# Order of a values group and the side products inside the odd gaps of a fused attention and FFN kernel

**Profiler page.** The page is one execution under the profiler, slowest core; times in us unless marked ns, Lnnn a source line. Parts: engine busy times, 40 slices in busy tenths (PEclk is TensorE's granted clock), DMA queues, the critical chain, the costliest instruction groups (busy, mean ns, idle before and its releaser), DMA issues.

```text
span 2334.2 us, 47370 instructions
## 1 busy us (share of the span) xinstructions
PE 2219.5 (95%) x20782; PEld 928.9 (40%) x20782; DVE 899.6 (39%) x1761; ACT 2006.0 (86%) x2160; POOL 96.3 (4%) x91
## 2 busy tenths in 40 slices
PE   6889999999999999999999999999999999999997
PEld 3333433443444344343444434434434333333344
DVE  4223334334443524435234343334333432423435
ACT  2679889998998998989989888988989999998882
POOL 0000000000000000000000000000000000000000
PEclk9899999999999999999999999999999999999998
DMA  4622425215141512315142231411413031310110
GB/s 127 169 75 76 91 67 117 68 45 145 49 100 36 127 40 74 89 32 118 45 94 64 50 97 45 100 64 36 103 49 73 20 80 47 49 46 17 47 47 20
DMA packets 154834, 165.67 MB, mean 71 GB/s; under 512 B 79248, under 2 KB 105232, under 8 KB 151728
## 3 DMA queue, kind: packets, MB, share of 16 engines
q1 hardware_dynamic: 152512, 162.31, 27.6%
q10 hardware_dynamic: 2096, 0.14, 0.1%
HBM read 86.45 MB, written 75.89 MB: 70 GB/s over the span
## 4 chain that ended last, share of the span: by engine, by line
PE 76%; ACT 16%; DVE 4%; DMA 1%; SPq 1%; issue 1%; ACTq 0%; DVEq 0%
PE ps_pv L681 33%; PE ps_scores L664 21%; PE ps_step L709 18%; ACT probs L987 15%; PE ps_scores L699 1%; ACT weight L1047 1%; PE ps_scores L694 1%; DVE den_all L1402 1%; SPq L498 1%; DMA q_parts<-parts 0%; DVE o_raw L1293 0%; DMA mu<-mu_k 0%; DMA v_kept<-v_rows 0%; ACTq L982 0%; DVE mixed_r L1276 0%
## 5 line engine op out<-in xcount | busy, mean ns | idle before, releaser
L987 ACT ACTIVATE probs<-ps_scores 128x1024 f32<-128x1024 f32 x2048 | 1937.4, 1032 | 225.0 <-PE ps_scores L664 224.4
L681 PE MATMUL ps_pv<-probs,vals 128*32 128x512 f32 x8192 | 1085.7, 609 | 11.9 <-DVE o_raw L1293 8.8
L664 PE MATMUL ps_scores<-q_aug,k_aug 49*128 49x512 f32 x4096 | 712.1, 438 | 51.9 <-ACT probs L987 36.0
L664 PEld LDWEIGHTS ps_scores<-q_aug,k_aug 49*128 49x128 f32 x4096 | 337.0, 185 | 712.0 <-ACT probs L987 660.9
L681 PEld LDWEIGHTS ps_pv<-probs,vals 128*32 128x32 f32 x8192 | 279.6, 141 | 274.4 <-issue 166.0
L1402 DVE RECIPROCAL den_all<-den_all 128x512 f32<-128x512 f32 x63 | 210.8, 3346 | 0.5
L1293 DVE COPY o_raw<-ps_pv 128x512 f32<-128x512 f32 x64 | 44.3, 691 | 316.9 <-PE ps_pv L681 316.8
L1204 DVE TENSOR_SCALAR weight<-ps_step,cen_sq 128x512 f32<-128x512 f32 x57 | 42.8, 750 | 222.9 <-PE ps_step L709 222.9
L1100 POOL TENSOR_TENSOR qk_sq<-qk 128x512 f32<-128x512 f32 x56 | 62.8, 1121 | 1115.2 <-DVE qk L1226 1115.2
L709 PE MATMUL ps_step<-h_t,wqkv 128*32 128x256 f32 x1600 | 106.0, 382 | 0.0
L1226 DVE COPY qk<-ps_step 128x512 f32<-128x512 f32 x56 | 38.6, 690 | 174.7 <-PE ps_step L709 174.7
(11 more groups left out here) (200 smaller groups left out, 1079.8 us busy)
## 6 DMA issues: line engine op xcount, KB each, us to landing
q_aug<-q_parts SPq DMA_DIRECT2D x128, 192.0 KB
k_aug<-k_parts SPq DMA_DIRECT2D x30, 768.0 KB, 11.5
k_parts<-parts SPq DMA_DIRECT2D x32, 512.0 KB, 2.8
q_parts<-parts SPq DMA_DIRECT2D x32, 512.0 KB, 2.8
x_ffn<-x SPq DMA_DIRECT2D x18, 512.0 KB, 4.1
v_kept<-v_rows SPq DMA_DIRECT2D x64, 128.0 KB, 2.5
k_parts<-parts SPq DMA_DIRECT2D x32, 256.0 KB, 3.0
q_parts<-parts SPq DMA_DIRECT2D x32, 256.0 KB, 3.5
```

What stands on the lines that cost most here:

```text
L664: mm = pe.matmul(ps_scores[:, g % RING, e, :], k_aug[rows, s % 2, pair, kt * P:(kt + 1) * P], q_aug[rows, u % 2, pair, :], start=True, sto ...
L681: mm = pe.matmul(ps_pv[32 * c:32 * c + 32, :], vals[:, s % 2, kt, :, c], probs[:, tick % PROB_SLOTS, c, :], start=(kt == 0), stop=(kt == K ...
L987: act.activation(probs[:, tick % PROB_SLOTS, 2 * pair:2 * pair + 2, :], ps_scores[:, g % RING, :, :], ACT.Exp).then_inc(probs_ready, 1)
```

**Timings so far.**

| what | value |
|---|---|
| time, median of 3 (lowest, highest) | 2336.01 us (2330.15, 2337.41) |
| profiled execution: time, span | 2336.01 us, 2334.2 us |
| TensorE matmul busy | 2219.5 us, 95% |
| ScalarE busy | 2006.0 us, 86% |
| VectorE busy | 899.6 us, 39% |
| chain that ended last | PE 76%, ACT 16%, DVE 4% |
| ScalarE exponentials | 2048 of 1032 ns |
| granted TensorE clock, mean | 0.987 of full speed |

**Task.**

```python
qkv = (layernorm(x) @ qkv_w.T).reshape(B, T, 3, H, 16)
q_weights = exp(sum((q[..., None, :] - centers) ** 2, -1) * inv_var)   # k_weights likewise
logits = einsum('bihs,bjhs,hs->bijh', q_weights, k_weights, amplitudes)
attention = softmax(logits / temp, axis=2)
x = x + einsum('bijh,bjhd->bihd', attention, v).reshape(B, T, D) @ out_w.T
y = layernorm(x); y_prev = y shifted by one token
r = sigmoid((mu_r * y + (1 - mu_r) * y_prev) @ W_r.T)
k = (mu_k * y + (1 - mu_k) * y_prev) @ W_k.T
x = x + r * (square(relu(k)) @ W_v.T)
```

**Patch.** In an even gap, which has two values groups, nothing changes: values, pieces, values. In an odd gap, which has one, `ticks[:-1]` was empty and `ticks[-1:]` held the group, so it came behind the pieces; with `ticks[:1]` and `ticks[1:]` it comes ahead of them. The instructions and the waits are the same.

```diff
                     scores(g)
 
-
                 ticks = values_in(gap)
-                for tick in ticks[:-1]:
+                for tick in ticks[:1]:
                     values(tick)
                 for task, name, part in PIECES_AT.get(name_of(gap), ()):
                     if task[0] == "ffn":
                         ffn_piece(task, name, part)
                     else:
                         prep_piece(task, name, part)
-                for tick in ticks[-1:]:
+                for tick in ticks[1:]:
                     values(tick)
```

**Forecast.** The prediction took TensorE, busy for 95% of the span, as the bound. It added 9 us of seams and 3 us of later step ends to 2336 us, 2348 us, and predicted 2347 us, between 2329 and 2374.

**After the run.** Change in run time: +0.72%.

| | before | after |
|---|---|---|
| time, median of 6 | 2335.43 us | 2351.22 us |
| lowest, highest | 2328.01, 2337.41 us | 2345.51, 2352.55 us |
| span of the profiled execution | 2334.2 us | 2345.7 us |
| TensorE matmul busy | 2219.5 us | 2227.3 us |
| granted TensorE clock, mean | 0.987 | 0.985 |

The ratio is 1.0072, with a 95% interval of 1.0056 to 1.0087: the new order is slower by 0.7%, 15.8 us by the medians.

A forecast was written before the change was run, and what follows sets the result against it.

The forecast's parts named there:

- TensorE sets the pace: Whole kernel: TensorE is busy for 95% of the span, so time it gains or loses between scores counts.
- a wait for probabilities can't appear: Values group of an odd gap: the gap's third scores already waited for a later exponential, so no such wait begins.
- The seam: Odd gaps: values gain 0.06 us, pieces lose 0.06 to 0.2 us; likeliest net 0.03 us in about 300 gaps, 9 us.
- The reason given for the seam: Pieces into scores: a piece product, shorter than a values product of 609 ns, hides less of the scores' 185 ns weight load.
- Later step ends: Steps ending in odd gaps end about 0.9 us later; perhaps one in twenty of some 300 meets busy VectorE, 3 us.
- The output bank at a unit's start: Wait for the output bank where a unit starts: it only changes gap, with nothing added to the sum.

**Why the prediction was right.**

The forecast was slower, 2347 us between 2329 and 2374; 2351.22 us was measured. The main cause is the one that it named first, the order of neighbours in TensorE's stream: an odd gap with side pieces takes 0.03 us longer, 7.1 us in 238 gaps. Waits for VectorE that grew by 6.7 us come close behind it, where 3 us were forecast. No single one of the terms carries the 15.8 us.

**TensorE sets the pace, and a wait for probabilities can't appear: right.** In the changed kernel the scores waited 35.4 us for exponentials, against 36.0 us before. TensorE stayed 95% busy.

**The seam: the place and the size right.** The prediction argued that values get cheaper by 0.06 us when pieces follow them, that pieces get dearer by 0.06 to 0.2 us when scores follow them, and that the likeliest net is 0.03 us in some 300 odd gaps, 9 us. Measured: values 0.97 to 0.91 us, 24 piece products 1.32 to 1.41 us, the gap 3.184 to 3.214 us. This fell in 238 gaps and came to 7.1 us; gaps whose side work is a transposition (50 of the 300) kept 2.508 us, and the prediction had counted them. The seam stayed at 0.030 us when VectorE's queue was made lighter, and in the gaps that kept the new order when 101 others got the old one back. That the likeliest value was met to the hundredth is in part luck, since the prediction's own range was 0 to 0.1 us.

**The reason given for the seam was wrong.** The prediction held that the pieces lose because a short piece product hides less of the scores' weight load than a long values product does, and it read from the timeline that values ahead of scores cost 0.06 us more than values ahead of pieces. That reading set 0.97 against 0.91 us, two groups that differ in what stands ahead of them too. Taken seam by seam over the whole trace, going into scores costs 0.114 us, behind values and behind pieces alike. In both cases the records of the scores' weight load start with the scores themselves (1008.05 us behind values, before the change, and 1018.64 us behind pieces, after it; both products start at the same times):

```profile
1008.05 0.53 PEld L664 LDWEIGHTS ps_scores<-q_aug,k_aug 49*128 49x128 f32 x6 [0.81 <-ACT probs L987]
```

```profile
1018.64 0.53 PEld L664 LDWEIGHTS ps_scores<-q_aug,k_aug 49*128 49x128 f32 x6 [0.41 <-issue]
```

What differs is the way out of scores: 0.024 us into pieces, 0.053 us into values. The old odd gap paid 0.024 + 0.114 us, the new one 0.053 + 0.114 us, and the difference is the 0.03 us measured. The sum didn't rest on the wrong reason, since its size was taken as a range. The Trainium skill, "TensorEngine Tiling (Array Packing)", Key Properties, says that a change of the tiling mode drains TensorE; the traces agree in so far as the seams measured here that cost something are those between the 49-row scores and the 128x32 products, and those between values and pieces, both 128x32, cost nothing. No run separates such a drain from the scores' weight load, so why the seams cost what they do stays open.

**Later step ends: the mechanism right, its reach too short.** The prediction gave 3 us, for one step in twenty that would meet a busy VectorE. The waits of pieces grew by 3.7 us, from 7.5 to 11.2 us. What it missed is that the copy that TensorE waits for need not be that of the step that ended late. In these traces VectorE works its queue off in order. When the FFN's output step ends 0.9 us later, its eviction, the layernorm behind it, the 3.35 us reciprocal and the copy of the next projection all come 0.9 us later without a pause, and TensorE meets that copy three gaps on: 1.52 us of wait in place of 0.67. Two tests show it. With the old order put back in the twelve odd gaps just ahead of the added waits (or holding one), the waits of pieces stayed at 11.3 us; the kernel took 2346.41 us, which the time of the changed kernel in its second series, 2346.06 us, does not tell from it. With the old order put back also where such chains start, and at unit starts, the kernel took 2339.75 us against 2346.06 us for the new order everywhere, run on the same chip, and the waits fell to those of before. With VectorE's queue made lighter (a copy for the reciprocal, one Newton round for three) the waits of pieces in the new order all but went, to 0.2 us; the new order then cost 8.8 us, which the times alone do not set apart from the 9.7 and 15.8 us of the full queue.

**The output bank at a unit's start "only changes gap": wrong.** This term was put at nothing and measured 3.0 us, nearly half of the added waits: the waits of values grew from 11.3 to 14.3 us. At most of the unit starts the prediction holds. Odd gaps in which a unit starts mostly grew by 0.07 to 0.11 us, of which 0.03 is the seam, and even ones whose first values group starts a unit mostly shrank, by up to 0.08 us. But at five unit starts the bank's copy stood in VectorE's queue behind an eviction or a chain that had come 0.9 us later, and TensorE waited 0.47 to 0.70 us longer at each. At one of them, first before the change, then after it:

```profile
888.95 1.09 PE L681 MATMUL ps_pv<-probs,vals 128*32 128x512 f32 x8 [0.47 <-DVE o_raw L1293]
```

```profile
891.98 1.09 PE L681 MATMUL ps_pv<-probs,vals 128*32 128x512 f32 x8 [1.17 <-DVE o_raw L1292]
```

The old order put back in twelve odd gaps, five of them just ahead of these starts or holding one, took four of the five added waits away: the waits of values were 11.9 us in all. A lighter queue of VectorE left all five, so neither the reciprocal nor the Newton rounds are what they hang on.

**The clock was not in the sum.** The granted clock was at its lower level, half of full speed, for 41.0 us of the gaps in the trace before, and for 47.8 us in the one after; half of that is lost, 3.4 us more. In both traces of the changed kernel the stretches lie in the same places, among them one in which 16 values products took 3.60 us for 1.95; the three short waits for exponentials just ahead of it stood there before the change too, and drew no half clock then. The executions that were timed only list their granted clock as well. Its mean over the nine executions of the changed kernel in the first series was 0.985; in the later series, on one chip, it was 0.9863 over six of the changed kernel and 0.9866 over 17 of the kernel before. So whether the change brings the clock down stays open. The seams alone do not: the kernel with the old order back where the chains start and at unit starts kept 190 of them and had 0.9874 over 12 executions on that same chip, and with VectorE's queue made lighter both orders had 0.9896.

The terms are: seams 7.1 us, waits 6.7 us, clock 3.4 us, less a remainder of about 2 us from gaps that got a little shorter, which make the 15.2 us by which the traced gaps differ. Without the clock that is about 12 us, and executions at equal clock agree: at 0.987 the spans are 2332.2 to 2334.6 us before and 2343.1 to 2344.5 us after, at 0.985 they are 2336.4 to 2337.8 us and 2345.7 to 2350.7 us, 11 to 12 us by the medians. The clock is also why the totals differ from series to series: 15.8 us where nearly all executions of the changed kernel had 0.985 or less, 9.7 us (1.0053, 1.0038 to 1.0068) where four of six had 0.987.

**What to carry to other kernels.**

Where one engine's stream sets the time, price a new order by the start-to-start distances of its groups, seam by seam: two groups may be compared only if one neighbour alone differs. 0.03 us in 238 places was 7 us of 2351. Then follow the last product of every group that moved: if another engine evicts it in order, the delay passes through everything queued without a pause behind that eviction, and the wait appears where the first engine meets the end of that chain, several groups later. To undo such a wait, move the start of the chain, which may or may not be the group ahead of the wait. Where times of two series are compared, compare the granted clocks first.

**What the runs showed of the hardware that was not expected.**

Two executions of the changed program, traced in different series, both at a granted clock of 0.985, agreed in all but two of 682 gaps within 0.05 us, half-clock stretches included. So differences of 0.03 us a gap, repeated over hundreds of gaps, are read safely from one trace of each kernel.

Going into the 49-row scores cost 0.114 us behind the long values products (128x512) and behind the shorter piece products (128x256) alike. Leaving them cost 0.053 us into values and 0.024 us into pieces, and nothing was lost between values and pieces.

The half-clock stretches differ between executions of one kernel too: eleven of the kernel with the new order in twelve gaps lie between 0.982 and 0.990, and between 2329.65 and 2345.18 us. Over all executions here 0.001 of granted clock goes with about 1.9 us, and the one stretch of half clock shown here cost 1.65 us (3.60 against 1.95 us).
